# First mixture of a two-layer decoder: one expert's rows weighed and the rows normalized on ScalarE, a group added in one VectorE operation

**Profiler page.** The page is one execution under the profiler, slowest core; times in us unless marked ns, Lnnn a source line. Parts: engine busy times, 40 slices in busy tenths (PEclk is TensorE's granted clock), DMA queues, the critical chain, the costliest instruction groups (busy, mean ns, idle before and its releaser), DMA issues. The chain is left out here.

```text
span 1374.5 us, 32764 instructions
## 1 busy us (share of the span) xinstructions
PE 1022.2 (74%) x12748; PEld 848.9 (62%) x12748; DVE 764.6 (56%) x2116; ACT 554.2 (40%) x1077; POOL 612.0 (45%) x793
## 2 busy tenths in 40 slices
PE   8956888888573599999727699999999984118730
PEld 4434566666472399999717588888889873015520
DVE  3666789898586633333396434555455543762215
ACT  3334555553220277777413233445444441004410
POOL 0003565655331467776531443445453420056864
PEclk9987999999655599999958768999899896558865
DMA  9002101000010011111222100100111000001324
GB/s 391 34 1 83 48 25 47 25 2 2 1 39 23 11 45 49 45 49 46 61 87 93 65 2 3 40 21 21 39 39 40 9 25 18 0 4 41 42 30 129
DMA packets 42359, 61.01 MB, mean 44 GB/s; under 512 B 5329, under 2 KB 34516, under 8 KB 40800
## 3 DMA queue, kind: packets, MB, share of 16 engines
q1 hardware_dynamic: 31968, 45.78, 9.7%
q0 software_dynamic: 10240, 13.12, 4.5%
HBM read 44.21 MB, written 15.20 MB: 43 GB/s over the span
## 5 line engine op out<-in xcount | busy, mean ns | idle before, releaser
L949 DVE TENSOR_REDUCE x_peak<-ps 128x4 f32<-128x308 f32 x256 | 113.1, 475 | 146.1 <-PE ps L865 143.6
L864 PE MATMUL ps<-x_kB,x_qT 32*128 32x256 f32 x512 | 157.4, 475 | 8.6 <-POOL x_kB L1118 5.4
L694 POOL TENSOR_TENSOR x_d<-x_r,x_m 128x648 f32<-128x648 f32 x64 | 105.9, 1656 | 80.6 <-DVE x_m L557 80.6
L883 PE MATMUL ps<-x_qT,x_kB 32*128 32x128 f32 (+1 forms) x1280 | 139.2, 334 | 1.5 <-ACT x_mT L1086 1.2
L149 POOL TENSOR_SCALAR veps<-mv 128x4 f32<-128x4 f32 x64 | 14.6, 228 | 256.5 <-DVE mv L144 256.4
L1561 DVE TENSOR_TENSOR tile_h<-tile_g,ps 128x512 f32<-128x512 f32 x72 | 49.5, 688 | 118.8 <-PE ps L1507 118.8
L1058 ACT ACTIVATE x_pT<-ps 128x512 f32<-128x512 f32 x128 | 76.4, 597 | 89.7 <-PE ps L886 86.5
L883 PEld LDWEIGHTS ps<-x_qT,x_kB 32*128 32x128 f32 (+1 forms) x1280 | 110.7, 203 | 2.4 <-issue 1.4
L865 PEld LDWEIGHTS ps<-x_kB,x_qT 32*128 32x128 f32 x512 | 104.2, 216 | 3.1
L1588 POOL DMA_INDIRECT moe_y<-tile_y,rt_dst x72 | 73.0, 1014 | 46.0 <-issue 31.3
L645 ACT ACTIVATE x_pT<-ps 128x768 f32<-128x768 f32 x64 | 51.8, 810 | 100.1 <-PE ps L491 99.9
(11 more groups left out here) (351 smaller groups left out, 2742.2 us busy)
## 6 DMA issues: line engine op xcount, KB each, us to landing
x_ctx<-ctx_win SPq DMA_DIRECT2D x8, 768.0 KB, 4.5
x_ctx<-ctx_rep SPq DMA_DIRECT2D x8, 720.0 KB, 4.9
moe_y<-moe_y SPq DMA_DIRECT2D x16, 256.0 KB, 3.3
expert_w<-w_T SPq DMA_DIRECT2D x3, 1024.0 KB, 6.9
x_T_sb<-x_T SPq DMA_DIRECT2D x2, 1024.0 KB, 7.7
x_tok_sb<-x_tok SPq DMA_DIRECT2D x1, 2048.0 KB, 13.8
expert_w<-gate_T SPq DMA_DIRECT2D x1, 2048.0 KB, 20.6
expert_w<-up_T SPq DMA_DIRECT2D x1, 2048.0 KB, 24.7
```

The lines of the kernel that those rows point to most:

```text
L694: e.tensor_tensor(c_d[:, u % 2, :, :, 0:WIN], windows(u), c_m[:, u % 2, :].unsqueeze(1).unsqueeze(3).broadcast_to([P, 3, 8, WIN]), ALU.sub ...
L864: e.matmul(to[:, :, 0:64].rearrange("p j (t k) -> p j t k", t=2), q_g, first, start=True, stop=True)
L883: e.matmul(ps[0:rows_T, 2 + g, at * S:(at + 1) * S], keys_of(a_kB[:, G % 2, i, :], g, T), a_qT[32 * g:32 * g + 32, G % 2, i * S:(i + 1) * ...
L949: e.tensor_reduce(a_peak[:, b % 2, g, 4 * att:4 * att + 4], ps[:, QUERY_BANKS[u % 3], 0:4 * SK].rearrange("p (j k) -> p j k", j=4), AX.X, ...
```

**Timings so far.**

| | before |
|---|---|
| median of 3 runs | 1381.06 us (1374.48 to 1385.24) |
| profiled execution: time / span | 1376.34 us / 1374.5 us |
| first weighted sum starts | 685.63 us |
| last copy of the stage starts | 723.85 us |
| VectorE busy, 685 to 725 us | 35.71 us |
| ScalarE busy, 685 to 725 us | 5.24 us |
| GpSimd busy, 685 to 725 us | 10.35 us |
| TensorE busy, 685 to 725 us | 9.44 us |
| granted TensorE clock, 685 to 725 us | 0.50 |
| DMA share, 685 to 725 us | 0.31 |

**Reference program.**

```python
h = x + jnp.einsum('bsh,oh->bso', _layer_norm(x, ln1_g, ln1_b), attn_w)
t = _layer_norm(h, ln2_g, ln2_b).reshape(-1, H)
logits = jnp.einsum('th,eh->te', t, gate_w)
top_vals, top_idx = jax.lax.top_k(logits, TOP_K)
rw = jax.nn.softmax(top_vals, axis=-1)
...
    oe = jnp.einsum('ti,hi->th', jax.nn.silu(g) * u, down_proj[e])
    out = out + comb[:, e:e + 1] * oe
return h + out.reshape(B, S, H)
```

**Change tried.** ScalarE multiplies the first expert's rows by their weights in the buffer. VectorE adds the four sequences of a group to `x_tok` with one operation, and then adds the second expert's rows as before, one weighted sum for each sequence. GpSimd makes `-mean * rstd` besides `rstd`, and ScalarE normalizes as `rstd * x + shift`, two groups behind its scaling. There are four row buffers instead of three. The memory sub-layer takes over the semaphores of an earlier stage, so that its waits get a base (`YB`); nothing else changes there.

```diff
-        y2 = sb("moe_y2", [P, 3, 2, GB, C], scope=m_scope)
+        y2 = sb("moe_y2", [P, 4, 2, GB, C], scope=m_scope)
+        fin_shift = sb("fin_shift", [P, NB], scope=m_scope)
...
-                if G >= 3:
-                    e.wait_ge(M.mixed, 2 * (G - 2))
+                if G >= 4:
+                    e.wait_ge(M.mixed, 2 * (G - 3))
...
         def mix_vector(e):
-            at = LN_AT["fin"]
-            for G in range(NG + 1):
-                if G < NG:
-                    e.wait_ge(y_in[G % 3], 32 * (G // 3 + 1))
-                    for k in range(2):
-                        for i in range(GB):
-                            b = G * GB + i
-                            ins = e.scalar_tensor_tensor(x_tok[:, b, :], y2[:, G % 3, k, i, :], weight[:, k, b:b + 1],
-                                                         x_tok[:, b, :], ALU.mult, ALU.add)
-                        ins.then_inc(M.mixed, 1)
-                        e.wait_ge(M.mixed, 2 * G + k + 1)
-                    layer_stats(e, at + G, G, x_tile(G))
-                if G >= 1:
-                    normalize(e, at + G - 1, G - 1, x_tile(G - 1), x_tile(G - 1)).then_inc(normed, 1)
+            for G in range(NG):
+                e.wait_ge(M.scaled, G + 1)
+                add_to_x(e, G, y2[:, G % 4, 0, :, :]).then_inc(M.mixed, 1)
+                e.wait_ge(M.mixed, 2 * G + 1)
+                for i in range(GB):
+                    b = G * GB + i
+                    ins = e.scalar_tensor_tensor(x_tok[:, b, :], y2[:, G % 4, 1, i, :], weight[:, 1, b:b + 1],
+                                                 x_tok[:, b, :], ALU.mult, ALU.add)
+                ins.then_inc(M.mixed, 1)
+                e.wait_ge(M.mixed, 2 * G + 2)
+                layer_stats(e, LN_AT["fin"] + G, G, x_tile(G))
...
         def mix_scalar(e):
-            for G in range(NG):
+            def scale(G):
+
+                e.wait_ge(y_in[G % 4], 32 * (G // 4 + 1))
+                for i in range(GB):
+                    b = G * GB + i
+                    ins = e.activation(y2[:, G % 4, 0, i, :], y2[:, G % 4, 0, i, :], ACT.Identity,
+                                       scale=weight[:, 0, b:b + 1])
+                ins.then_inc(M.scaled, 1)
+
+            def normalized(G):
+                e.wait_ge(M.shift, 2 * G + 2)
+                for i in range(GB):
+                    b = G * GB + i
+                    ins = e.activation(x_tok[:, b, :], x_tok[:, b, :], ACT.Identity, scale=rstd[:, b:b + 1],
+                                       bias=fin_shift[:, b:b + 1])
+                ins.then_inc(normed, 1)
+
+            def renew(G):
                 e.wait_ge(xT_full, RENEWED["fin"] + G + 1)
                 e.copy(x_T[:, group(G), :], bank4(G % 2)).then_inc(xT_free, 1)
 
+            for G in range(NG + 3):
+                if G < NG:
+                    scale(G)
+                if 0 <= G - 2 < NG:
+                    normalized(G - 2)
+                if 0 <= G - 3 < NG:
+                    renew(G - 3)
+
         def mix_gpsimd(e):
             for G in range(NG):
-                layer_rstd(e, LN_AT["fin"] + G, G)
+                at = LN_AT["fin"] + G
+                layer_rstd(e, at, G)
+                e.tensor_scalar(fin_shift[:, group(G)], mv[:, group(G), 0], -1.0, None, ALU.mult).then_inc(M.shift, 1)
+                e.wait_ge(N.rstd, at + 1)
+                e.wait_ge(M.shift, 2 * G + 1)
+                e.tensor_tensor(fin_shift[:, group(G)], fin_shift[:, group(G)], rstd[:, group(G)],
+                                ALU.mult).then_inc(M.shift, 1)
```

More of the change, by code:

```diff
@@ L445, in build @@
                     USE7[job_] = len(USE7)
+        X_END = (len(USE7), len(USE7), *[NU] * 7, NB, NB // 2, NB // 2, NB // 2, NG, 2, 2, 2 * NG)
         def x0_tensor(e):
@@ L1191, in build @@
                     "hot_hi1 hot_used routed xg_turned xT gate_up g wide h2 down y_out gathered0 gathered1 "
-                    "gathered2 gathered3 scattered0 scattered1 scattered2 scattered3 y_in0 y_in1 y_in2 mixed "
+                    "gathered2 gathered3 scattered0 scattered1 scattered2 scattered3 y_in0 y_in1 y_in2 y_in3 scaled shift mixed "
                     "rows_out0 rows_out1 rows_out2")
@@ L1195, in build @@
         scattered = [M.scattered0, M.scattered1, M.scattered2, M.scattered3]
-        y_in = [M.y_in0, M.y_in1, M.y_in2]
+        y_in = [M.y_in0, M.y_in1, M.y_in2, M.y_in3]
         rows_out = [M.rows_out0, M.rows_out1, M.rows_out2]
@@ L1596, in mix_sync @@
             for G in range(NG):
-                if G >= 3:
-                    e.wait_ge(M.mixed, 2 * (G - 2))
+                if G >= 4:
+                    e.wait_ge(M.mixed, 2 * (G - 3))
                 for k in range(2):
-                    e.dma_start(y2[:, G % 3, k, :, :],
-                                tokens_of(moe_y[k * NB * S:(k + 1) * NB * S, :], G)).then_inc(y_in[G % 3], 16)
+                    e.dma_start(y2[:, G % 4, k, :, :],
+                                tokens_of(moe_y[k * NB * S:(k + 1) * NB * S, :], G)).then_inc(y_in[G % 4], 16)
         def mix_vector(e):
-            at = LN_AT["fin"]
-            for G in range(NG + 1):
-                if G < NG:
-                    e.wait_ge(y_in[G % 3], 32 * (G // 3 + 1))
-                    for k in range(2):
-                        for i in range(GB):
-                            b = G * GB + i
-                            ins = e.scalar_tensor_tensor(x_tok[:, b, :], y2[:, G % 3, k, i, :], weight[:, k, b:b + 1],
-                                                         x_tok[:, b, :], ALU.mult, ALU.add)
-                        ins.then_inc(M.mixed, 1)
-                        e.wait_ge(M.mixed, 2 * G + k + 1)
-                    layer_stats(e, at + G, G, x_tile(G))
-                if G >= 1:
-                    normalize(e, at + G - 1, G - 1, x_tile(G - 1), x_tile(G - 1)).then_inc(normed, 1)
+            for G in range(NG):
[9 more added lines that the diff above has]
+                layer_stats(e, LN_AT["fin"] + G, G, x_tile(G))
         def mix_tensor(e):
@@ L1626, in mix_scalar @@
         def mix_scalar(e):
-            for G in range(NG):
+            def scale(G):
[13 more added lines that the diff above has]
+            def renew(G):
                 e.wait_ge(xT_full, RENEWED["fin"] + G + 1)
                 e.copy(x_T[:, group(G), :], bank4(G % 2)).then_inc(xT_free, 1)
+            for G in range(NG + 3):
[5 more added lines that the diff above has]
+                    renew(G - 3)
         def mix_gpsimd(e):
             for G in range(NG):
-                layer_rstd(e, LN_AT["fin"] + G, G)
+                at = LN_AT["fin"] + G
[5 more added lines that the diff above has]
+                                ALU.mult).then_inc(M.shift, 1)
         def moe_left(e):
             e.wait_ge(xT_free, RENEWED["fin"] + NG)
-        Y = signals("mem", "chain act mask wc_full wc v_full v s_full s out added")
+        Y, YB = second_life("mem", "chain act mask wc_full wc v_full v s_full s out added", X, X_END)
         y_scope = ExitStack()
@@ L1655, in memory_tensor @@
             e.matmul(ps[:, 7, 0:P], W("w_write"), W("w_read"), start=True, stop=True).then_inc(Y.wc_full, 1)
-            e.wait_ge(Y.wc, 1)
+            e.wait_ge(Y.wc, YB.wc + 1)
             e.wait_ge(setup, EDGE)
@@ L1661, in memory_tensor @@
                     if G >= 2:
-                        e.wait_ge(Y.v, G - 1)
+                        e.wait_ge(Y.v, YB.v + G - 1)
                     for i in range(GB):
@@ L1667, in memory_tensor @@
                     if G >= 2:
-                        e.wait_ge(Y.s, G - 1)
+                        e.wait_ge(Y.s, YB.s + G - 1)
                     for i in range(GB):
@@ L1676, in memory_tensor @@
                     s = g % 2
-                    e.wait_ge(Y.s, g + 1)
-                    e.wait_ge(Y.v, g + 1)
+                    e.wait_ge(Y.s, YB.s + g + 1)
+                    e.wait_ge(Y.v, YB.v + g + 1)
                     if g >= 2:
-                        e.wait_ge(Y.added, g - 1)
+                        e.wait_ge(Y.added, YB.added + g - 1)
                     for i in range(GB):
@@ L1693, in memory_scalar @@
             e.activation(m_sm[:, 4:5], col("log_alpha"), ACT.Exp).then_inc(Y.act, 1)
-            e.wait_ge(Y.chain, 2)
+            e.wait_ge(Y.chain, YB.chain + 2)
             e.activation(m_sm[:, 3:4], m_sm[:, 2:3], ACT.Ln).then_inc(Y.act, 1)
-            e.wait_ge(Y.act, 3)
+            e.wait_ge(Y.act, YB.act + 3)
             e.activation(mT0[:, :], diffs, ACT.Exp, scale=m_sm[:, 3:4]).then_inc(Y.act, 1)
@@ L1699, in memory_scalar @@
                 s = G % 2
-                e.wait_ge(Y.v_full, G + 1)
+                e.wait_ge(Y.v_full, YB.v_full + G + 1)
                 if G >= 2:
-                    e.wait_ge(Y.out, G - 1)
+                    e.wait_ge(Y.out, YB.out + G - 1)
                 e.copy(vC[:, s, :, :], bank4(s)).then_inc(Y.v, 1)
@@ L1708, in memory_vector @@
```

(18 more changed lines are left out.)

**Estimate beforehand.** VectorE was taken to pace the mixing stage; 9.5 us saved less 1.3, 1 and a little waiting gave 7 us, for a stage of 31.5 instead of 38.8 us. The kernel was forecast at 1373 us, range 1364 to 1383.

**Outcome.** New time over old: 0.9928, so faster.

Over 20 runs each the changed kernel took 1372.87 us (median, 1356.36 to 1380.0) and the kernel before 1377.37 us (1366.46 to 1385.24). The medians are 4.5 us apart, a quotient of 0.9967. The ratio is 0.9928, 95% interval 0.9903 to 0.9953: it takes of each kernel only the runs within 1.5% of its shortest, which here leaves out the five longest runs of the changed kernel and none of before. The profiled execution has a span of 1373.4 us, 1.1 us less than before, and that alone would mislead: in this trace the mixing stage begins 8.5 us later (its first load is issued at 690.33 us, not 681.82), after stages whose code is the same in both kernels.

The account below looks back on a forecast made before the run.

Parts of the forecast that it names:

- VectorE sets the pace, and what it loses shortens the stage: Mixing stage: VectorE's work falls from 34.4 to 25 us, a gain of some 9.5 us that reaches the kernel's end.
- The price at both ends: Mixing stage: first sum waits about 1.3 us for ScalarE's scaling; GpSimd operations and slower normalizing lengthen the tail about 1 us.
- ScalarE takes 3.0 to 3.6 us a group and it hides: Mixing stage: ScalarE's eight 128x128 operations and copy match or slightly exceed VectorE's share; an early start hides most.
- The strongest way to the other side: ScalarE's small operations don't overlap: 4.3 us a group plus pauses, stage 39 to 41 us, kernel 1383 us; no separate chance given.
- The stage would take 31.5 us: The mixing stage, up to ScalarE's last copy, was to take 31.5 instead of 38.8 us.
- The little waiting: Mixing stage: an unsized allowance for waiting, subtracted with 1.3 and 1 us from the 9.5 us gain to give 7.
- The transfers are ahead: Mixing stage: transfers run ahead of VectorE's pace; no size given.
- The total: Whole kernel: 1373 us, 7 us or half a per cent gained; within 1% of before had chance 0.84.

**Why the prediction was right.**

**The main cause.** The kernel gained because VectorE, which had paced the mixing stage without a pause, needs 3.07 us a group instead of 4.54. The stage, from the first operation on loaded rows to ScalarE's first table load behind the last copy, went from 38.8 to 32.1, 32.0 and 31.8 us in three traces, 6.9 us; the median of 20 runs went from 1377.37 to 1372.87 us, and the mean of 38 runs is 7.9 ± 2.6 us below that of 66 runs of before. With the engines' work as before and only the fourth row buffer and the taken-over semaphores kept, the kernel's time stood at 1.0003 of before (0.997 to 1.0036) and the stage at 38.8 us, so the stage's gain comes from the engines' work alone.

**VectorE sets the pace, and what it loses shortens the stage.** Right. I had put 9.5 us on it, the trace shows 9.2 (34.4 to 25.2 us from its first sum to its last statistics). The whole-group addition took 0.66 to 0.69 us, as a like one with an operand in PSUM did before. The normalizing is the larger part: with it alone moved the stage was 33.9 us, 4.9 of the 6.9 us. With the weighted sums alone changed the stage was 36.6 and 36.8 us, 2.1 us; of the 3.5 us that this saves on VectorE (eight groups of 4.10 instead of 4.54 us) 1.3 are spent on waiting for the first scaling. Together they give 7.0, which the whole change nearly reaches.

**The price at both ends.** I had put 1.3 us on VectorE's wait for the first scaling, measured 1.30 (the four operations take 1.28). For the longer tail, behind the last statistics, I had said about 1 us, it was 1.2: two more GpSimd operations with their hand-overs, and four ScalarE operations in 1.65 us where VectorE took 1.12.

**ScalarE takes 3.0 to 3.6 us a group and it hides.** Right: 3.18 us where it runs without idle time, against 3.07 that VectorE wants. It begins ahead of VectorE and delays it, by its own slower pace, only at the last two groups, by 0.2 us together (3.14 and 3.19 us from addition to addition). It hides because the stage is short: its lead was used up by then. The strongest way to the other side, that its small operations don't overlap and cost 4.3 us a group, failed on that: four take 1.28 or 1.65 us, 0.3 us less than four times 395 or 487 ns.

**The stage would take 31.5 us.** It took 31.8 to 32.1. The 31.5 doesn't follow from my own sum: 9.5 less 1.3, 1 and a little waiting is 7, and 38.8 less 7 is 31.8. Measured it is 9.2 - 1.3 - 1.2 = 6.7 in the trace with 32.1 us. Eight groups of 3.07 us would be 24.6 us, and VectorE took 25.2: it lost 0.2 at the last two groups, and 0.3 at the second one, whose scaling came late because ScalarE had waited for its rows. The little waiting that I had allowed for covers part of that; the tail cost 0.2 more than I had said. "The transfers are ahead" was thus not quite so for ScalarE: it waited 2.1 and 0.5 us for the second and third group's rows. In the trace with 31.8 us it waited 1.6 us for the second group's, and VectorE was not held up there.

**The total.** 1373 us against 1372.87. That this hits so closely is luck. I had subtracted from a median of three runs, 1381.06, which 20 runs put at 1377.37, and 1381 less 7 is 1374, not 1373. The medians moved by 4.5 us where I had said 7, so that too high a start and too large a gain cancel; the mean of 38 runs moved by 7.9 ± 2.6, and the stage, which the change acts on, by 6.9. I took the width from the spread of those three runs and had no cause for it. The runs showed what it goes with: the longer a run, the lower TensorE's mean granted clock, 1.15 us for 0.001, and the first load of the mixing stage, behind stages whose code is the same in all kernels, was issued anywhere from 681.8 to 691.0 us in eight traces.

**Open.** The mean of 18 runs with the weighted sums alone is 7.4 ± 3.4 us below before, and the stage gives only 2.1. At equal clock it is 3.0 ± 1.2 us; why its runs had the higher clock isn't settled. For the normalizing alone it is 1.7 ± 1.4 us at equal clock, less than the stage's 4.9. What each part brings rests on the stage in the traces, not on the kernel's time.

**What to carry to other kernels.**

When one engine paces a stage, price the moved work on the engine that takes it in its own operations, with their overlap, and add what the hand-over costs once at the start and once at the end: here 9.2 us saved became 6.7. Both hand-overs cost nearly the same, 1.3 us at the start for the scaling and 1.2 at the end for the normalizing; the normalizing paid more because it takes 1.0 us a group off the pacing engine (4.54 to 3.52) and the weighted sums 0.4 (4.54 to 4.10). Count how often a piece of work stands on the path: of the eight normalizations only six stood ahead of the last statistics. Where a kernel spreads by more than the change is worth, measure the stage in the trace, check that the stages outside it hold, and don't trust one ratio: the same kernel gave 0.9928, 1.0008 and 0.9894.

**What the hardware showed unasked.**

GpSimd's small addition of epsilon takes 0.23 us alone or beside VectorE's normalizing, and 0.57 to 0.76 us when it starts during the whole-group addition. Timeline of the changed kernel:

```profile
704.84 0.66 DVE L169 SCALAR_TENSOR_TENSOR x_tok_sb<-x_tok_sb,moe_y 128x512 f32<-128x512 f32 x1
705.01 0.57 POOL L149 TENSOR_SCALAR veps<-mv 128x4 f32<-128x4 f32 x1 [0.63 <-DVE mv L144]
```

It ends at 705.58, just behind the end of the addition at 705.50, as though it had waited for it, and the longer ones too end 0.1 us behind the addition. One that began 0.09 us ahead of the addition (698.58) took 0.23. With the weighted sums alone changed the same operation mostly coincides with the normalizing and takes 0.23 us, and 0.57 the once that it met the addition. Beside the weighted sums of 128x128 this did not happen: with only the normalizing moved it took 0.23 us, and the power behind it 1.25 us instead of 1.04. Timeline of that kernel:

```profile
719.43 2.29 DVE L1613 SCALAR_TENSOR_TENSOR x_tok_sb<-moe_y,rt_weight,x_tok_sb 128x128 f32<-128x128 f32 x8
719.60 0.23 POOL L149 TENSOR_SCALAR veps<-mv 128x4 f32<-128x4 f32 x1 [1.23 <-DVE mv L144]
719.91 1.25 POOL L151 TENSOR_TENSOR rstd<-veps,minus_half 128x4 f32<-128x4 f32 x1
```

The Trainium skill, GPSIMD Engine Reference, section "8. Key points", states contention of GpSimd with VectorE instructions that have two inputs in SBUF. The traces agree in that the addition and the weighted sums, which slow GpSimd, have two such inputs and the normalizing one; why the long addition costs up to 0.5 us and the short sums at most 0.2 is not settled here. It cost VectorE nothing: in the middle of the stage GpSimd had time to spare.
